# Projection, norm and FFN of each two-step tile placed between the later steps of a two-layer LSTM

**Profiler page.** How to read it: one execution, slowest core, us unless ns; L and a number is a source line. 1 busy time by engine, 2 the same in 40 slices (tenths; PEclk the granted TensorE clock), 3 DMA queues, 4 the chain that set the end, 5 groups by cost and what they waited for, 6 DMA issues and landing times.

```text
span 561.3 us, 5914 instructions
## 1 busy us (share of the span) xinstructions
PE 497.9 (89%) x1976; PEld 314.8 (56%) x1976; DVE 416.9 (74%) x758; ACT 153.0 (27%) x328; POOL 230.7 (41%) x246
## 2 busy tenths in 40 slices
PE   5899999998897989959988999999987958967976
PEld 4788888887542556747832232323223546755754
DVE  3499999798589659767735777877741697898980
ACT  0123433223112114530022333333332062322221
POOL 1545555373302523870053444544420325345451
PEclk9999999999797989967998999999987568978986
DMA  8999998511930000100000000000000000000000
GB/s 328 424 420 422 422 378 312 208 63 25 430 150 0 2 1 0 39 0 0 2 0 1 0 0 0 0 0 0 1 2 0 0 0 2 0 0 20 19 20 19
DMA packets 8134, 52.02 MB, mean 93 GB/s; under 512 B 936, under 2 KB 1968, under 8 KB 2992
## 3 DMA queue, kind: packets, MB, share of 16 engines
q1 hardware_dynamic: 8112, 51.74, 22.9%
HBM read 50.69 MB, written 1.05 MB: 92 GB/s over the span
## 4 chain that ended last, share of the span: by engine, by line
PE 46%; DVE 31%; ACT 7%; issue 6%; DMA 5%; POOL 3%; SPq 1%; DVEq 0%; POOLq 0%
PE ps L1273 15%; PE ps L1237 9%; PE ps L1428 5%; PE ps L1336 5%; DMA arena<-in_x 5%; DVE arena L1075 3%; PE ps L1520 3%; PE ps L1490 3%; DVE cst L1084 2%; ACT arena L677 2%; PE ps L1233 2%; DVE arena L936 2%; DVE bst L800 2%; DVE arena L1080 2%; ACT arena L683 2%
## 5 line engine op out<-in xcount | busy, mean ns | idle before, releaser
L1273 PE MATMUL ps<-arena 128*128 128x256 f32 x512 | 114.3, 385 | 8.6 <-DMA arena<-in_x 8.6
L1273 PEld LDWEIGHTS ps<-arena 128*128 128x128 f32 x512 | 98.6, 193 | 23.5 <-DMA arena<-in_x 9.8
L383 POOL TENSOR_TENSOR arena<-arena,pooled 128x2048 f32<-128x2048 f32 x16 | 58.9, 3683 | 63.7 <-DVE pooled L887 63.7
L1428 PE MATMUL ps<-arena,h0T 128*64 128x512 f32 x256 | 64.1, 625 | 0.4 <-ACT h0T L690 0.4
L612 ACT ACTIVATE arena<-arena 128x2048 f32<-128x2048 f32 x16 | 30.6, 1911 | 88.8 <-POOL arena L383 88.8
L882 DVE TENSOR_REDUCE pooled<-arena 128x128 f32<-128x2048 f32 x16 | 36.4, 2277 | 18.9 <-DMA arena<-in_xg 18.9
L1336 PE MATMUL ps<-high,x_high_low 128*128 128x512 f32 x128 | 41.0, 434 | 0.5 <-ACTq L667 0.2
L885 DVE TENSOR_REDUCE pooled<-arena 128x128 f32<-128x2048 f32 x16 | 36.4, 2275 | 4.2 <-PE ps L1237 4.2
L894 DVE TENSOR_REDUCE pooled<-arena 128x128 f32<-128x2048 f32 x16 | 36.4, 2277 | 1.3 <-ACT arena L612 1.3
L1520 PE MATMUL ps<-gu_parts,xq_parts 128*128 128x512 f32 (+1 forms) x144 | 35.6, 406 | 1.3 <-ACT xq_parts L751 1.3
L1075 DVE TENSOR_TENSOR arena<-ps,arena 128x512 f32<-128x512 f32 x32 | 22.0, 686 | 18.1 <-PE ps L1428 17.3
(11 more groups left out here) (181 smaller groups left out, 830.9 us busy)
## 6 DMA issues: line engine op xcount, KB each, us to landing
arena<-in_xg SPq DMA_DIRECT2D x16, 1024.0 KB, 15.7
arena<-in_x SPq DMA_DIRECT2D x15, 1024.0 KB, 13.8
arena<-in_lstm_w SPq DMA_DIRECT2D x1, 4096.0 KB, 22.2
arena<-in_convw SPq DMA_DIRECT2D x3, 1024.0 KB, 17.0
arena<-in_experts SPq DMA_DIRECT2D x1, 2048.0 KB, 7.6
arena<-in_w_gu SPq DMA_DIRECT2D x1, 1408.0 KB, 10.7
params<-in_params SPq DMA_DIRECT2D x1, 1038.0 KB, 25.7
arena<-in_convw SPq DMA_DIRECT2D x2, 512.0 KB, 6.1
```

The source lines that it names most:

```text
L383: pool.tensor_tensor(xg[n % XG], xg[n % XG], bc(mean[:, c % 2, cc * CR + r0:cc * CR + r0 + P].unsqueeze(2), [P, P, BS]), ALU.subtract).the ...
L1273: ins = e.matmul(ps[:, 2 * (c % 2) + o, 0:CR], convw[:, k, cc, o * P:(o + 1) * P], xin[:, k // 4, k % 4, cc], start=(k == 0 and cc == 0), ...
L1428: ins = e.matmul(ps[u * SEQ:(u + 1) * SEQ, bank], src[:, cc], lstm_w[:, w, cc, u], start=(start and cc == 0), stop=(stop and cc == DC - 1))
```

**Timings so far.**

- time, median of 3 runs: 560.14 us (559.21 to 562.8)
- the profiled execution's own time: 563.08 us
- its span: 561.3 us, 5914 instructions
- TensorE (PE) busy: 497.9 us (89%)
- VectorE (DVE) busy: 416.9 us (74%)
- GpSimd (POOL) busy: 230.7 us (41%)
- ScalarE (ACT) busy: 153.0 us (27%)
- LSTM gates of all steps, L1428: 289 to 424 us of the span

**Reference program.**

```python
h = _L0_tok_ref(x, ...)                       # 16-frame convolution, pooled std and max, projection, norm
h = h + _L0_attn_ref(_layernorm(h), ...)      # RWKV
h = h + _L0_ffn_ref(_layernorm(h), ...)       # 8 experts
h = h + _L1_attn_ref(_layernorm(h), ...)
h = h + _L1_ffn_ref(_layernorm(h), ...)

def _L1_attn_ref(input_seq, ...):
    def step(carry, x_t):                     # two layers; scanned over the 16 steps
        x = x_t
        for l, (w_ih, w_hh, bias) in enumerate(layer_params):
            h, c = carry[l]
            i, f, g, o = split(x @ w_ih.T + h @ w_hh.T + bias)
            c = exp(f) * c + exp(i) * tanh(g)
            h = sigmoid(o) * tanh(c)
            new_carry.append((h, c)); x = h
        return tuple(new_carry), x
    proj_out = gelu(lstm_out @ proj_w.T + proj_b)
    x = proj_out + input_seq
    return norm(x) * ln_g + ln_b

def _L1_ffn_ref(x, w_gate, w_up, w_down):     # 256 -> 704 -> 256
    gate, y = fp4_linear(x, w_gate), fp4_linear(x, w_up)
    return fp4_linear(silu(gate) * y, w_down)

def fp4_linear(x, w):                         # both rounded to a 4-bit grid, one scale per 16 values
    return fp4_quant_dequant(x) @ fp4_quant_dequant(w).T
```

**Patch.** The LSTM's loop is written out, with one PSUM bank a layer and the layer inputs read in place from `xt` and `yt` instead of being copied step by step by GpSimd. From step 3 on, every odd step carries the projection and the Gelu of one tile, the following even and odd steps its norms and the rounding of its FFN input. At steps 8, 9, 10, 12 and 14 the gate and up products of tiles 0 to 4 stand in the order, at 11, 12, 13 and 15 the down products of tiles 0 to 3; the rest follows the last step. The weights are quantised two pieces a step in steps 0 to 6 and transposed in steps 6 to 10. Silu is computed as x(1 + tanh(x/2)), with its half in the block scales, and ScalarE returns to the Exp functions after each Gelu. The `keep_warm` calls around the LSTM and in the FFN go. Core of the diff, in the order ScalarE, VectorE, TensorE after the declarations (GpSimd's order follows the same pattern):

```diff
...
+        xq_parts = sb("xq_parts", [P, 2, 2, DC, P], F32R)
...
-        hT = [sb("h0T", [P, 2, DC, SEQ]), sb("h1T", [P, 2, DC, SEQ])]
+        h0T = sb("h0T", [P, 2, DC, SEQ])
...
+        QUANT = (8, 9, 10, 12, 14, 16)
...
+            def rows_scaled(j):
+                pool.wait_ge(xq_diff, j + 1)
+                times_blocks(xn[:, j], xq_slot(j)[0], D, xq_ready)
...
+            def gelu(j):
+                e.wait_ge(lp_ready, j + 1)
+                if j >= 2:
+                    e.wait_ge(skip_added, j - 1)
+                e.activation(gelu_out[:, j % 2], ps[:, 0 if j == TILES - 1 else 6, 0:D], ACT.Gelu).then_inc(gelu_ready, 1)
+            def exp_back():
+                e.activation(lgs[:, 0], lgs[:, 1], ACT.Exp)
...
+            def tanh_gate(j):
                 e.wait_ge(gu_ready, j + 1)
                 if j >= 1:
                     e.wait_ge(gu_used, j)
-                e.activation(ff_silu, ps[:, GB * (j % 2):GB * (j % 2 + 1)].rearrange("p a b -> p (a b)")[:, 0:INNER],
-                             ACT.Silu).then_inc(silu_ready, 1)
-
-            keep_xq(0)
-            silu(0)
-            keep_xq(1)
-            silu(1)
-
-            e.wait_ge(last_scales, 1)
-            for j in range(GT, TILES):
-                e.activation(xn[:, j], h[:, j], ACT.Identity, bias=rs[:, 3, j:j + 1], scale=rs[:, 1, j:j + 1]
-                             ).then_inc(last_normed, 1)
-            silu(2)
-            for j in range(TILES):
+                e.activation(ff_tanh, gu[:, 0:INNER], ACT.Tanh, scale=0.5).then_inc(tanh_ready, 1)
...
+            for t in range(T):
+                if t >= 2:
+                    keep_state1(t - 2)
+                if t in QUANT:
+                    keep_xq(QUANT.index(t))
+                lstm_act(0, t + 1)
+                if t >= 5 and t % 2:
+                    last_norm((t - 5) // 2)
+                if t in (11, 12, 13, 15):
+                    keep_hqt((11, 12, 13, 15).index(t))
+                if t == 7:
+                    keep_gu(2)
+                    high_gu()
+                lstm_tanh(0, t + 1)
+                if t < 6:
+                    if t:
+                        lstm_act(1, t)
+                    keep_state0(t)
+                    if t:
+                        lstm_tanh(1, t)
+                else:
+                    lstm_act(1, t)
+                    lstm_tanh(1, t)
+                if t == 6:
+                    keep_gu(0)
+                    keep_gu(1)
+                if t in (8, 9, 10):
+                    keep_dn(t - 8)
+                if t in (11, 12, 13, 15):
+                    keep_down((11, 12, 13, 15).index(t))
+                if t >= 3 and t % 2:
+                    gelu((t - 3) // 2)
+                if t >= 6:
+                    keep_state0(t)
+                if t >= 3 and t % 2:
+                    exp_back()
+                if t in QUANT:
+                    tanh_gate(QUANT.index(t))
+            keep_state1(T - 2)
+            keep_xq(5)
+            lstm_act(1, T)
+            last_norm(6)
+            lstm_tanh(1, T)
+            tanh_gate(5)
+            keep_state1(T - 1)
+            keep_hqt(4)
+            gelu(7)
+            keep_down(4)
+            keep_xq(6)
+            tanh_gate(6)
+            keep_hqt(5)
+            keep_down(5)
+            last_norm(7)
+            keep_xq(7)
+            tanh_gate(7)
+            keep_hqt(6)
+            keep_down(6)
+            keep_hqt(7)
+            keep_down(7)
...
+            def skip_stats(j):
+                e.wait_ge(skip_added, j + 1)
+                stats(lambda i: xn[:, i], j, 1, variance_ready)
+            def gained(j):
+                link(e.scalar_tensor_tensor(row_tmp, xn[:, j], mv[:, j, 0:1], rows[:, 4, :], ALU.subtract, ALU.mult))
+            def final_rows(j):
+                if j == 0:
                     e.wait_ge(offset_added, 1)
-                    for j in range(j0, j0 + GT):
-                        e.wait_ge(gelu_ready, j + 1)
-                        links(e.tensor_tensor(xn[:, j], xn[:, j], xtp4[:, j], ALU.add), j == j0 + GT - 1)
-                else:
-                    e.wait_ge(skip_added, GT)
-                stats(xj, j0, GT, variance_ready)
-                affine(xj, lambda j: xtp4[:, j], rows[:, 4, :], lambda j: h[:, j], lambda j: h[:, j], j0, GT)
-
-            def last_stats(g):
-                stats(lambda j: h[:, j], GT * g, GT, variance_ready)
                 inverse_root()
-
-            def last_norm(j0, n):
-                for j in range(j0, j0 + n):
-                    links(normalize(xn[:, j], h[:, j], j), j == j0 + n - 1)
-
-            def quantise(j0, n, s, diff):
-
-                fp4(xn[:, j0:j0 + n].rearrange("p j d -> p (j d)"), n * D, xflat[:, j0 * D:(j0 + n) * D], s, diff)
+                link(e.scalar_tensor_tensor(h[:, j], row_tmp, rs[:, 1, j:j + 1], h[:, j], ALU.mult, ALU.add))
+                stats(lambda i: h[:, i], j, 1, variance_ready)
+            def last_scale(j):
+                inverse_root()
+                e.scalar_tensor_tensor(rs[:, 3, j:j + 1], mv[:, j, 0:1], -1.0, rs[:, 1, j:j + 1], ALU.mult, ALU.mult
+                                       ).then_inc(last_scales, 1)
+            def rows_unit(j):
+                e.wait_ge(last_normed, j + 1)
+                xb = xn[:, j].rearrange("p (b k) -> p b k", k=BLK)
+                scale, inv = xq_slot(j)
+                link(e.tensor_reduce(scale, xb, AX_X, ALU.max, apply_absolute_value=True))
+                link(e.tensor_scalar(scale, scale, 1.0 / 6.0, 1e-12, ALU.mult, ALU.max))
+                link(e.reciprocal(inv, scale))
+                link(e.tensor_scalar(inv, inv, STICKY, None, ALU.mult))
+                link(e.tensor_tensor(xb, xb, bc(inv.unsqueeze(2), [P, D // BLK, BLK]), ALU.mult))
...
+                link(e.scalar_tensor_tensor(x, ff_tanh, 1.0, gu[:, 0:INNER], ALU.add, ALU.mult))
+                e.tensor_tensor(x, x, gu[:, INNER:2 * INNER], ALU.mult).then_inc(gu_used, 1)
...
+            weights_scale(0)
+            for t in range(T):
+                lstm_pre(0, t + 1)
+                if t >= 4 and t % 2 == 0:
+                    skip_stats(t // 2 - 2)
+                if t >= 5 and t % 2:
+                    last_scale((t - 5) // 2)
+                lstm_cell(0, t + 1)
+                if 2 * t < WP:
+                    weights_steps(2 * t)
+                    weights_scale(2 * t + 1)
+                if t:
+                    lstm_pre(1, t)
+                    if t >= 4 and t % 2 == 0:
+                        gained(t // 2 - 2)
+                    lstm_cell(1, t)
+                if 2 * t < WP:
+                    weights_steps(2 * t + 1)
+                    if 2 * t + 2 < WP:
+                        weights_scale(2 * t + 2)
+                if t >= 4 and t % 2 == 0:
+                    final_rows(t // 2 - 2)
+                if t - 1 in QUANT:
+                    inner_round(QUANT.index(t - 1))
+                if t >= 5 and t % 2:
+                    rows_unit((t - 5) // 2)
+                    rows_round((t - 5) // 2)
+                if t in QUANT:
+                    inner_scales(QUANT.index(t))
+            skip_stats(6)
+            gained(6)
+            final_rows(6)
+            lstm_pre(1, T)
+            last_scale(6)
+            lstm_cell(1, T)
+            rows_unit(6)
+            rows_round(6)
+            inner_scales(5)
+            inner_round(5)
+            skip_stats(7)
+            gained(7)
+            final_rows(7)
+            last_scale(7)
+            rows_unit(7)
+            rows_round(7)
+            inner_scales(6)
+            inner_round(6)
+            inner_scales(7)
+            inner_round(7)
...
-            for half in range(2):
-                if half:
-                    keep_warm(3, 4)
-                e.wait_ge(xn3_ready, GT + 2 * half + 2)
-                    for i in (2 * half, 2 * half + 1):
-                        ins = e.transpose(ps[:, 6 + cc, i * P:(i + 1) * P],
-                                          xn[:, GT + i, cc * P:(cc + 1) * P], ident[:])
-            ins.then_inc(xt3_turned, 1)
-            e.wait_ge(lstm_in, 16)
-            keep_warm(2, 4)
...
-            with e.Fori(2, T - 2, 2) as t:
-                for k in range(2):
-                    recurrent0(t + k, k)
-                    turn_state(1, t + (k - 1))
-                    layer1(t + (k - 1), 1 - k)
-                    turn_state(0, t + (k + 1))
-                    input_part(t + (k + 1), 1 - k)
...
+            def turn_state0(t):
+                e.wait_ge(l_h[0], t + 1)
+                if t >= 2:
+                    e.wait_ge(hT_ready[1], t - 1)
+                e.transpose(ps[:, 2, 0:P], hrow[:, 0], ident[:]).then_inc(h_turned[0], 1)
+            def turn_state1(t):
+                e.wait_ge(l_h[1], t + 1)
+                e.wait_ge(hT_ready[0], min(t + 2, T))
```

(238 more changed lines are left out.)

384 lines of the change are left out of this document (116 added, 268 removed).

**Effect.** New time over old: 1.0188, so slower.

The kernel takes 571.93 us (median of 4 runs, 568.76 to 573.03) against 560.71 us in the same session: ratio 1.0188, 95% interval 1.0133 to 1.0243. It is slower. The profiled execution took 568.76 us with a span of 566.8 us; it is the fastest of the four, and the one profiled before the change, at 563.08 us, is slower than the median there.

What follows compares the result with a forecast made beforehand. TensorE was taken to bound the LSTM and nothing the second stage; 284 + 127 + 80 = 491 us if TensorE never waited, plus about 10 for the end, some 10 for the last tile and 8 to 10 of stalls: 520 us, range 502 to 541.

Steps and rivals of the forecast that it cites:

- stalls in the LSTM, mostly the switches to Gelu and back: In the LSTM: ScalarE's table switches, 1.28 us each, twice a tile, just where the state is copied; 8 to 10 us.
- TensorE alone for the limit of the LSTM: LSTM before the change, 289 to 424 us: TensorE is the limit, 126.8 busy of 135 us.
- 284 us for the start of the LSTM's products: Before the LSTM: 2.58 us and a second group of unused matmuls go, so the first step starts near 284 us.
- 207 us of TensorE's work at full clock: LSTM and second stage: TensorE's work of 127 and 80 us, were it never to wait.
- 29 us in which it does nothing: On top of 491 us: about 10 end, some 10 last tile's chain, 8 to 10 LSTM stalls; about 520 us.
- The end of the kernel: After the last step: about 10 us of last sum and store, some 10 us of last tile's chain with little beside it.
- The second stage: From 424 to 562 us before the change: about five tiles' work moves under the LSTM, recovering waiting and low clock.
- The named way to the other side: Twelve later LSTM steps: state's chain waits behind norm and rounding work, 5 us or more each; near 575 us; slower 0.05.
- totals of 192 us on VectorE: LSTM and second stage: VectorE's 94.5 + 97.6 us need about as long as TensorE's, so the two cannot hide each other fully.

**Why the prediction was wrong.**

The forecast was 520 us, range 502 to 541, and faster with 0.92. The kernel takes 571.93 us and is 1.9% slower than before.

**The main cause.** The change squeezes the quantisation of the FFN weights from 14 steps into 7, two pieces a step instead of one, so that the FFN can begin in step 8. With two pieces VectorE's order is longer than TensorE's products: 10.4 us a step, against 8.2 before, while TensorE waits. With the quantisation left out, the changed kernel takes 548.11 us and is 2.3% faster than the kernel before (ratio 0.9767, against 1.0188 with it); the packing put alone into the kernel before makes that one 2.6% slower (1.0258). Quantisation costs 1.5% of the kernel's time before the change and, by the two ratios 0.9767 and 1.0188, 4.2% after it. The 2.7% between the two are more than the measured slowdown of 1.9%. The packed pieces cost the kernel before about as much: 4.1%, from 0.9852 without any to 1.0258.

**The step that failed: "stalls in the LSTM, mostly the switches to Gelu and back", 8 to 10 us.** TensorE is idle for 42.3 us from the first to the last bias addition (29.6 in steps 0 to 7, 12.7 later). The switches weren't it: with Tanh in place of Gelu, so without any, the kernel takes 568.87 us. With the quantisation left out, 24.9 of the 42.3 us remain. So the weight pieces account for 17.4 us of the idle time, and the other stalls alone are more than the forecast allowed for: 5.0 us of them are step 0, and 8.4 us from step 8 on are waits for a tile's FFN input, the last operation on which is GpSimd's scaling, the same with the pieces and without (us in total, times, longest):

```profile
PE ps L1499 <- POOL xn L490: 8.4, 3, 4.7
```

The forecast nowhere priced two pieces a step, and it took TensorE alone for the limit of the LSTM before the change. The trace of that kernel shows VectorE as full. Here is a step from its middle (its length, then busy time and number of instructions of TensorE, its weight loads, VectorE, ScalarE and GpSimd), and the two operations of a cell in it that last longer beside GpSimd:

```profile
364.07:371.98 7.91, 7.62 (x36) 2.30 (x34) 6.26 (x18) 2.81 (x10) 3.74 (x8) 1.00 0.00 0
368.40 0.88 DVE L1080 TENSOR_TENSOR arena<-arena,cst 128x128 f32<-128x128 f32 x1 [0.48 <-ACT arena L677]
369.52 0.68 DVE L1084 TENSOR_TENSOR cst<-arena 128x128 f32<-128x128 f32 x1
```

VectorE is busy for 6.26 of 7.91 us, and its only waits for another engine in them are 0.72 us inside each of the two cells, for ScalarE. With the pieces left out of that kernel a step takes 7.7 us, and VectorE waits 1.1 us for TensorE in each half step: one piece a step already made VectorE the limit, by 0.2 us. The other operations of one more piece add 1.8 us (0.46, 0.18, 0.28, 0.26, 0.31 and 0.32), so about 9.7 us were to be expected from that trace. With VectorE's part of the pieces alone, and GpSimd's left out, 8.7 us a step were measured: the two operations above, at 0.29 us each without GpSimd beside them, then save 1.0 us. GpSimd's part, beside which small operations last longer, brings the step to 10.4.

**The sum, term by term.** The forecast took 284 us for the start of the LSTM's products, 207 us of TensorE's work at full clock and 29 us in which it does nothing. Measured are 283.0, 219.1 and 64.7 us, which make the span of 566.8. The start was right. The work was short by 12 us, and that is the clock, which the forecast put at full: it was 0.92, 0.95 and 0.82 in the three stages, 0.70 in step 0. Each stage's busy time multiplied by its clock makes about 201 us at full clock, an estimate. Idle time was short by 36 us, and nearly all of it is the stalls in the LSTM.

**What was right.** The end of the kernel: 20 us in which little runs beside the last tile and the store were forecast after the last step, and TensorE is idle for 21.8 of the last 57.3 us. The second stage did shrink from 138.5 to 57.3 us, and from step 8 on 26 us are won.

**Why the mechanism brings little even so.** Moving the work into the LSTM cut TensorE's busy time from 239.3 to 219.1 us (from the first LSTM product on), at a better clock and without the unused matmuls; but its idle time grew from 33.4 to 64.7 us. Without quantisation it is 47.0 us, still more than before: 12.2 in steps 0 to 7, 12.7 from step 8 on, 21.9 at the end. Some waits by tile didn't vanish when the work moved: the 8.4 us for GpSimd's scaling now stand in the LSTM. With both kernels stripped of the quantisation, 548.11 and 553.48 us, the interleaving with all that goes with it is worth about 1%; the intervals of the two ratios, 0.9699 to 0.9835 and 0.9764 to 0.994, overlap.

**The named way to the other side.** It was that the state's chain would wait in each of the twelve later steps behind the inserted norm and rounding work, by 5 us or more, to end near 575 us. The chain did wait behind VectorE work, but behind other work and in other steps: the weight pieces in steps 0 to 6. That its 575 us lie near the measured 571.93 is chance. With the pieces left out, steps 1 to 3 run at 7.9 us, and the steps 4 to 7, with norms, products and transposes added to them, at 11.1; TensorE is idle for 6.2 of their 44.5 us, so about 1.5 us a step and not 5.

**What stays open.** 548 us without quantisation are still 28 above the forecast. Step 0 takes 13.0 us there, against 6.5 in the kernel before. The trace shows where some of it goes. The five VectorE operations of its first cell, beside GpSimd's addition of the residual's offset, last 3.3 us together, 1.4 in a middle step before the change. TensorE stands idle for 4.9 us, and the eight products behind that take 3.68 us at a granted clock of 0.50, which is 1.2 GHz, where eight such take 1.9 at full clock. Before the change it stood idle there for 1.8 us, and the granted clock was 0.75 in the last 2.6 us of the step. What the missing unused matmuls would have saved, or the addition at another place, wasn't tried. Nor was a schedule with one piece a step over 14 steps and a later FFN.

**What to carry to other kernels.**

When work is squeezed into fewer steps of a chain, add up each engine's time for the steps it goes to, with the waits inside the chain, and not for the whole kernel: totals of 192 us on VectorE looked harmless here, while seven steps were over-full. An engine at 80% in steady state, with a chain that already waits for another engine, has no room for a second helping of the same work. And ask whether waits between dependent pieces vanish or only change places: here TensorE's idle time doubled while its busy time fell by 20 us.

**What the runs showed of the hardware.**

A VectorE operation on 19 values a partition (the `tensor_scalar` of L1107 after the change) takes 0.53 us beside GpSimd's tensor operations and ends 0.03 us behind one of them; with GpSimd's part of the pieces left out it takes 0.18 us. The `tensor_scalar` behind the reciprocal takes 0.56 and 0.26, the first product of the cell, with two inputs, 0.48 and 0.29. The reduction (0.46) and the reciprocal (0.28) last the same in both.
The Trainium skill, SBUF — State Buffer, section "Who interferes with whom", says that VectorE and GpSimd share one pair of SBUF ports, an exclusive lock: `tensor_scalar` can take it for the whole instruction in a two-port mode, a VectorE operation with two SBUF inputs contends with GpSimd's reads, and `tensor_reduce` never contends on trn2. These traces agree (0.53 against 0.18 us, 0.48 against 0.29, and 0.46 in both).

Fifteen table loads of 1.28 us each in ScalarE's order changed the time by 0.3%, within the intervals, although fourteen of them stand between the LSTM's activations. The Trainium skill, ScalarE: Activation LUTs, section "What ACT_TABLE_LOAD costs", gives about 1283 ns for one load, which the trace shows, and about 1380 ns more for a drain, so some 2.66 us a switch. The drain is not seen in this trace: the first load begins 0.01 us behind the activation ahead of it, the first Gelu 0.02 us behind the load, so the switch took 1.31 us.
